# Half of the slots' sums of squares moved from ScalarE to VectorE's statistics, with one pow for each chunk

**Trace summary.** How to read it: one execution, slowest core, us unless ns; L and a number is a source line. 1 busy time by engine, 2 the same in 40 slices (tenths; PEclk the granted TensorE clock), 3 DMA queues, 4 the chain that set the end, 5 groups by cost and what they waited for, 6 DMA issues and landing times.

```text
span 691.8 us, 11800 instructions
## 1 busy us (share of the span) xinstructions
PE 616.2 (89%) x4212; PEld 538.2 (78%) x4212; DVE 451.8 (65%) x1067; ACT 372.3 (54%) x944; POOL 290.0 (42%) x286
## 2 busy tenths in 40 slices
PE   1467999999999999898888888889899999999997
PEld 1356887888788788777878777757788999999997
DVE  6698998899889888667765655355676333333334
ACT  1676766666676667346655787553575322222220
POOL 5885676667666755545745221222000011111110
PEclk9988999999999999999999999999999999999999
DMA  5600010001000000000000100152300699999973
GB/s 130 175 2 2 1 64 11 1 2 63 11 2 1 7 0 1 1 0 1 1 1 19 51 2 1 59 141 109 149 2 2 169 296 312 319 323 312 328 242 109
DMA packets 24066, 59.23 MB, mean 86 GB/s; under 512 B 5496, under 2 KB 13040, under 8 KB 24008
## 3 DMA queue, kind: packets, MB, share of 16 engines
q1 hardware_dynamic: 19616, 53.70, 24.1%
q0 software_dynamic: 4128, 4.57, 3.0%
q10 hardware_dynamic: 264, 0.20, 0.1%
HBM read 53.70 MB, written 1.57 MB: 80 GB/s over the span
## 4 chain that ended last, share of the span: by engine, by line
PE 56%; DVE 19%; ACT 9%; POOL 7%; issue 6%; DMA 2%; SPq 0%; DVEq 0%; ACTq 0%; POOLq 0%
PE mm L184 12%; PE mm L1781 8%; PE op L1799 7%; PE mm L1787 5%; PE op L184 5%; DVE uc L799 4%; PE mm L949 4%; ACT xn L395 2%; PE tp L896 2%; POOL nb L268 1%; PE op L1767 1%; DVE YN L1530 1%; DVE hs L843 1%; PE op L1769 1%; DVE sl2T L1605 1%
## 5 line engine op out<-in xcount | busy, mean ns | idle before, releaser
L1396 POOL DMA_DIRECT2D oall<-osb x30 | 20.8, 694 | 174.7 <-DVE osb L1618 174.7
L1626 DVE SCALAR_TENSOR_TENSOR ac<-mm,b1b,gl 128x128 f32<-128x128 f32 x128 | 36.0, 344 | 87.7 <-ACT gl L1493 87.7
L799 DVE SCALAR_TENSOR_TENSOR uc<-u,pc,uc 128x512 f32<-128x512 f32 (+1 forms) x96 | 77.9, 825 | 18.1 <-ACT uc L530 15.9
L1493 ACT ACTIVATE gl<-mm,b1b 128x128 f32<-128x128 f32 x128 | 36.5, 367 | 97.7 <-PE mm L1787 97.7
L395 ACT ACTIVATE xn<-X,nb,rs 128x192 f32<-128x192 f32 x80 | 37.3, 538 | 62.3 <-POOL nb L268 62.3
L184 PE MATMUL mm<-uchi,whi_z 128*128 128x512 f32 (+1 forms) x160 | 66.2, 414 | 5.2 <-ACT dec L569 5.2
L184 PE MATMUL mm<-uchi,wlo_z 128*128 128x512 f32 (+1 forms) x160 | 63.7, 398 | 0.0
L1781 PE MATMUL mm<-sl2T,w1b 128*128 128x128 f32 x512 | 62.5, 275 | 0.0
L1781 PEld LDWEIGHTS mm<-sl2T,w1b 128*128 128x128 f32 x512 | 61.2, 192 | 0.3
L306 POOL TENSOR_TENSOR sglo<-sig,sghi 128x512 fp32r<-128x512 f32 x16 | 23.6, 1478 | 65.5 <-ACT sghi L545 65.4
L1799 PE MATMUL op<-w2b,ac 128*128 128x192 f32 x256 | 50.2, 339 | 0.2 <-DVE ac L1626 0.2
(11 more groups left out here) (287 smaller groups left out, 1691.1 us busy)
## 6 DMA issues: line engine op xcount, KB each, us to landing
w1b<-w SPq DMA_DIRECT2D x32, 768.0 KB, 8.7
w2b<-w SPq DMA_DIRECT2D x32, 384.0 KB, 4.8
wsl<-wsl SPq DMA_DIRECT2D x8, 576.0 KB
b2b<-b SPq DMA_DIRECT2D x32, 96.0 KB, 6.9
oall<-osb POOLq DMA_DIRECT2D x30, 96.0 KB, 7.4
wst_z<-wz SPq DMA_DIRECT2D x4, 576.0 KB, 4.4
wst_u<-wu SPq DMA_DIRECT2D x4, 384.0 KB, 3.6
out<-X SPq DMA_DIRECT2D x8, 192.0 KB, 2.3
```

The lines of the kernel that those rows point to most:

```text
L799: dv.scalar_tensor_tensor(out=o, in0=u[r, p, h, :, k:k + S], scalar=pc[r, l, h, W1 + k - 1:W1 + k], in1=o, op0=ALU.mult, op1=ALU.add).then ...
L1493: ac.activation(gl[:, n % 2, c, :], MM[2 * (n % 2) + 1][:, c * P:(c + 1) * P], ACT.Gelu_apprx_tanh, bias=b1b[:, k, HID // P + c:HID // P + ...
L1626: dv.scalar_tensor_tensor(out=ac2[:, n % 2, c, :], in0=MM[2 * (n % 2)][:, c * P:(c + 1) * P], scalar=b1b[:, k, c:c + 1], in1=gl[:, n % 2, ...
```

**Old kernel.**

| what | value |
|---|---|
| time, median of 3 runs | 697.78 us (696.03 to 698.3) |
| profiled execution: time, span | 693.57 us, 691.8 us |
| busy, share of the span | PE 89%, DVE 65%, ACT 54%, POOL 42% |
| dispatch in the span | from about 380 to 441.6 us, four chunks |

**Reference program.**

```python
logits1 = jnp.einsum('bGgd,esd->bGges', xg, phi)        # groups of 64 tokens, 128 slots
disp1 = jax.nn.softmax(logits1, axis=2)
comb1 = jax.nn.softmax(logits1.reshape(b, G, g, E1 * S1), -1)
slots = jnp.einsum('bGgd,bGges->bGesd', xg, disp1)
yn = _l2norm(slots) * scale * gamma2[None, None, :, None, :]    # _l2norm: t * rsqrt(sum(t*t) + 1e-6)
means = yn.reshape(b, G, E1, m, ns, d).mean(axis=4)
```

**Patch.** ScalarE squares only the first two banks (groups 0 to 3 of a chunk). VectorE takes mean and variance of groups 4 to 7 with bn_stats and bn_aggr, and makes the scaled sum of squares from them in four small dependent operations. There is one V2 and one pow for each chunk, over all eight columns, and V2 now stands ahead of the next chunk's max_disp in VectorE's order.

```diff
@@ GpSimd
                 for a in range(NC):
-                    for c in range(2):
-                        cs = slice(4 * c, 4 * c + 4)
-                        pl.wait_ge(s["v2_ok"], 2 * a + c + 1)
-                        pl.tensor_tensor(sm1[:, a % 2, P2, cs], sm1[:, a % 2, V2, cs], mhalf[:, 0:4], ALU.pow).then_inc(s["pow_ok"], 1)
+                    pl.wait_ge(s["v2_ok"], a + 1)
+                    pl.tensor_tensor(sm1[:, a % 2, P2, :], sm1[:, a % 2, V2, :], mhalf[:, 0:8], ALU.pow).then_inc(s["pow_ok"], 1)
                     if a + 2 < NC:
                         gain(pl, a + 2)
@@ ScalarE
-                    for t in range(TPC):
+                    for t in range(2):
                         ac.wait_ge(s["f_sl"], TPC * a + t + 1)
                         if t == 0:
                             ac.wait_ge(s["f_z"], a + 1)
                         for g in range(2):
                             n = 2 * t + g
-                            if TPC * a + t or g:
-                                ac.wait_ge(s["sq_ok"], 8 * a + n)
+                            if a or n:
+                                ac.wait_ge(s["sq_ok"], 4 * a + n)
                             ac.activation(sq[:], SL[t][:, g * D:(g + 1) * D], ACT.Square, scale=sm1[:, a % 2, RZ, n:n + 1],
                                           accum_out=sm1[:, a % 2, SS, n:n + 1]).then_inc(s["sq_ok"], 1)
@@ VectorE
+        def start(ins):
+
+            ins.then_inc(ts["dv_ch"], 1)
+            keep["chain"][0] += 1
+
+        def wait_all(dv):
+            dv.wait_ge(ts["dv_ch"], keep["chain"][0])
...
                     def gains(c):
 
                         cs = slice(4 * c, 4 * c + 4)
-                        dv.wait_ge(s["pow_ok"], 2 * a + c + 1)
+                        dv.wait_ge(s["pow_ok"], a + 1)
...
+                    def squares(t):
+
+                        dv.wait_ge(s["f_sl"], TPC * a + t + 1)
+                        dv.wait_ge(s["f_z"], a + 1)
+                        for g in range(2):
+                            start(dv.bn_stats(st1[:, 2 * (t - 2) + g, :], SL[t][:, g * D:(g + 1) * D]))
+
+                    squares(2)
+                    squares(3)
+                    wait_all(dv)
+                    for n in range(4):
+                        start(dv.bn_aggr(mv1[:, n, :], st1[:, n, :]))
+                    wait_all(dv)
+                    ss, rz = sm1[:, p, SS, 4:8], sm1[:, p, RZ, 4:8]
+                    link(dv.tensor_tensor(ss, mv1[:, :, 0], mv1[:, :, 0], ALU.mult))
+                    link(dv.tensor_tensor(ss, ss, mv1[:, :, 1], ALU.add))
+                    link(dv.scalar_tensor_tensor(out=ss, in0=ss, scalar=float(D), in1=rz, op0=ALU.mult, op1=ALU.mult))
+                    link(dv.tensor_tensor(ss, ss, rz, ALU.mult))
+                    dv.wait_ge(s["sq_ok"], 4 * a + 4)
+                    dv.tensor_scalar(sm1[:, p, V2, :], sm1[:, p, SS, :], EL2, None, ALU.add).then_inc(s["v2_ok"], 1)
                     if a + 1 < NC:
                         max_disp(dv, a + 1)
-                    for c in range(2):
-                        dv.wait_ge(s["sq_ok"], 8 * a + 4 * c + 4)
-                        cs = slice(4 * c, 4 * c + 4)
-                        dv.tensor_scalar(sm1[:, p, V2, cs], sm1[:, p, SS, cs], EL2, None, ALU.add).then_inc(s["v2_ok"], 1)
                     gains(0)
                     gains(1)
```

More of the change, by code:

```diff
@@ L1129, in mixture @@
         sq = sb("sq", [P, D])
+        st1 = sb("st1", [P, 4, 6])
+        mv1 = sb("mv1", [P, 4, 2])
         sm1 = sb("sm1", [P, 2, 10, 8])
@@ L1376, in _ @@
                 for e in range(E1N):
-                    pl.wait_ge(s["v2_ok"], 2 * NC + e + 1)
+                    pl.wait_ge(s["v2_ok"], NC + e + 1)
                     if e >= 2:
@@ L1435, in _ @@
                         if e >= 2:
-                            ac.wait_ge(s["v2_ok"], 2 * NC + e - 1)
+                            ac.wait_ge(s["v2_ok"], NC + e - 1)
                         if e == 0:
@@ L1440, in _ @@
                             if e or q:
-                                ac.wait_ge(s["sq_ok"], 8 * NC + E2N * e + q)
+                                ac.wait_ge(s["sq_ok"], 4 * NC + E2N * e + q)
                             ac.activation(sq2[:], MM[m + q // 2][:, (q % 2) * D:(q % 2 + 1) * D], ACT.Square,
@@ L1511, in _ @@
                     if a >= 2:
-                        dv.wait_ge(s["sq_ok"], 8 * (a - 1))
+                        dv.wait_ge(s["sq_ok"], 4 * (a - 1))
                     dv.reciprocal(sm1[:, p, RZ, :], sm1[:, p, ZD, :]).then_inc(s["f_z"], 1)
@@ L1557, in _ @@
                     p, m = e % 2, 2 * (e % 2)
-                    dv.wait_ge(s["sq_ok"], 8 * NC + E2N * (e + 1))
+                    dv.wait_ge(s["sq_ok"], 4 * NC + E2N * (e + 1))
                     dv.tensor_scalar(sm2[:, p, 0], sm2[:, p, 2], EL2, None, ALU.add).then_inc(s["v2_ok"], 1)
@@ L1561, in _ @@
                         copy_query(e - 1)
-                    dv.wait_ge(s["pow_ok"], 2 * NC + e + 1)
+                    dv.wait_ge(s["pow_ok"], NC + e + 1)
                     for q in range(E2N):
```

**Outcome.** Change in run time: +0.33%.

The changed kernel takes 698.70 us (median of 20 runs, 696.18 to 701.18) against 696.16 us for the kernel before, run beside it (median of 20, 692.70 to 698.90). The ratio of the two sets of runs, taken by their means, is 1.0033, with a 95% interval from 1.0017 to 1.0049: slower by a third of a per cent, about 2.3 us.

A forecast was written before the change was run, and what follows sets the result against it. Dispatch was taken as a chain of short dependent steps, bound by when the first YN starts, with the second group right behind. Chunk terms 1.1 + 0.35 + 0.65 - 0.4 made 1.7 us slower: 699.3 us, from 696.8 to 701.6.

The forecast's parts named there:

- The last chunk: Dispatch's last chunk: first half's gains wait for the second half's sums and the longer pow; YN starts about 1.1 us later.
- Pow of eight columns: GpSimd's pow in each dispatch chunk: 1.6 us for eight columns, estimated from 0.55 for one and 1.01 for four.
- The other side: Pow hardly grows from four columns to eight: 0.6 us back per chunk, 0.7 us faster, 697.1 us; faster given 0.12.
- Chunk 2: Third chunk of dispatch: the first YN comes 0.65 us later by the last chunk's steps, and 0.65 us is lost.
- Chunks 0 and 1: Dispatch's first two chunks: 0 loses 0.35 us, its second group sparing a pow wait; 1 gains 0.4 us from earlier squares.
- The sum: All four chunks of dispatch: 1.1 + 0.35 + 0.65 - 0.4 = 1.7 us slower.
- nothing later absorbs the loss: Behind dispatch: no later stretch of the kernel wins back any of the 1.7 us.

**Why the prediction was right, and where its sum was short.**

The main cause, shown: the grouping makes the kernel slower. (YN are the normed slots of a chunk, eight writes in two halves; the gains are the factors that VectorE makes from pow's results, by one small operation for each half, just ahead of YN.) The first half's gains wait for the second half's sums and then for a pow of eight columns, 1.64 us instead of 1.01, and nothing runs under it that the chunk needs. With two pows of four columns in place of the one, and VectorE's statistics kept, the kernel took 1.0003 times the time before (0.9986 to 1.0021); with the grouping alone, on ScalarE's squares, it took 1.0130 times (1.0109 to 1.0152); with both, as changed, 1.0033 (1.0017 to 1.0049). So the statistics are a help under the grouping, which costs more than they give back; with two pows, all V2 behind the last sum, they are worth about nothing.

- **The direction and the size of the time.** The prediction said slower by 1.7 us within dispatch, 699.3 us, and gave 0.58 to a time that stays the same and 0.30 to a slower one. Measured were 698.70 us against 696.16 of the kernel before, and by the ratio about 2.3 us of loss, or 0.33%, with an interval that does not reach 1. That 698.70 lies below 699.3, though the loss was larger than forecast, is luck: the forecast was counted from 697.78 us, the median of three runs, which lay 1.6 us above the 696.16 of twenty. (697.78 and 1.7 make 699.5 and not 699.3.)
- **The last chunk: right.** It was said that V2 of the first half had run its pow under ScalarE's other squares, and that YN would start 1.1 us later without that. It started 1.11 us later (7.63 us after VectorE's second copy to DT began, 6.52 before), and the chunk became 1.12 us longer. With two pows behind the last sum YN started 7.01 us after the same copy, so the wide pow is 0.62 us of it; with the first half's V2 also put ahead of the aggregates it started after 5.80, so the overlap that was given up is worth 1.21 us, and the earlier sums had made up for part of it.
- **Pow of eight columns: right.** 1.6 us was read off a line through one column (0.55) and four columns (1.01); it took 1.64. The other side, that pow hardly grows with columns, was what would have made the kernel faster, by 0.7 us; it did not hold.
- **Chunk 2: about right.** 0.65 us were forecast, 0.55 measured. Statistics, aggregates and the four linked operations took what the same operations took elsewhere in the kernel, 0.2 us from one linked operation to the next.
- **Chunks 0 and 1: a term was missing.** A loss of 0.35 us and a gain of 0.4 us were forecast, a loss of 0.93 and of 0.05 measured: 1.03 us too little in sum. The term that was missing is GpSimd's product for a later chunk: the forecast took the small operation that makes the gains to last as long in every chunk, and gave its meeting with the product no price. In the kernel before the first instance came ahead of the product (389.09 against 390.00 us in chunk 0). With one pow a chunk the product begins as the pow ends, 0.07 us ahead of that operation, which then lasts 0.54 us, and 0.30 for the second half. With the product held back until the fifth YN, they lasted 0.16 and 0.15, and the fifth YN came 0.52 us earlier in both chunks. The Trainium skill (SBUF — State Buffer, section "Who interferes with whom") says that a VectorE instruction with two inputs in SBUF contends with a GpSimd instruction that reads SBUF. The trace agrees: the gains' operation has both inputs in SBUF and grew from 0.16 to 0.54 us, and the writing of YN, with one of its inputs in PSUM, took 1.39 us for four with the product beside it and without it. But pow has its inputs in SBUF as well, and beside a running pow of four columns the gains' operation stayed at 0.16 us, which that rule alone would not give; there the measurement decides. The kernel before had paid the price once in chunk 0 (0.56 us at 390.60), and the forecast read it as something else: it gave 0.4 us back there, since the second half would no longer wait for a second pow. That pow had ended at 390.03, 0.57 us before the operation began; the second half's YN was late by the product.
- **A quarter of a microsecond in chunk 0 goes with TensorE's clock, which the forecast left out.** Of the 0.93 us, 0.67 are there when the fifth YN starts. The rest appears behind it: TensorE waited 1.53 us for YN and then took 2.45 us for eight passes that took 1.33 before; the mean granted clock from 392 to 400 us was about 0.8, a mixture of its two levels (1.2 and 2.4 GHz). With the product held back the wait was 1.16 us, the clock stayed at 1.00, and the chunk was 0.77 us shorter, 0.52 of it at YN. With the grouping on ScalarE's squares TensorE waited 2.17 to 2.56 us in the four chunks, and its eight passes took 2.45 us in each; the granted clock fell to 0.50 in chunk 0. That a longer wait by itself drops the clock is not shown: in the changed kernel's last chunk TensorE waited 1.81 us and kept it, where it had lost it after 1.53.
- **The sum.** Dispatch grew by 2.65 us in the traces. With the product held back it was 60.52 us, so 1.28 us are the collision with what followed it, and 1.37 are the pow and the lost overlap, less what the earlier sums give, where 1.7 were forecast; by chunks 0.16, -0.46, 0.55 and 1.12 us, where the forecast had 0.35, -0.4, 0.65 and 1.1. That nothing later absorbs the loss holds up to the last pow of the experts, which starts 33.44 us behind dispatch's last copy in both traces. After that the changed kernel's trace is 0.61 us shorter: from 44 to 50 us behind that copy TensorE's granted clock was 1.00, and 0.72 in the trace of before. What set it is open; it was 1.00 with the grouping alone too, and 0.72 with two pows.

**What to carry to other kernels.**

Two short operations merged into one longer one can lose an overlap: look in the trace at what ran under the first of the two, and price the merged one by its own size, not as one of the old. When work moves in an engine's order, look at what that engine starts next, and at who reads the same memory at that moment. Where the span of two traces differs, compare stretches by their own length before the difference is given to the change.

**What the hardware showed that was not expected.**

- A pow on GpSimd did not slow the gains' operation beside it: 0.16 us at 437.67 us, in the kernel with two pows, while the second ran until 438.61. The product of 128x192 elements on the same engine more than tripled it (0.54 us).
- The sums of half the slots take VectorE about as long as ScalarE: 2.5 us from the first of four statistics (1.28 us together) over four aggregates (0.38) to the end of the four dependent operations (0.2 from one to the next), where ScalarE needed about 0.57 us for each square with its accumulator, and 2.3 us for four. The gain is that both engines work side by side: all eight sums were ready 0.72 us earlier in the last chunk.
- TensorE's granted clock differed between two traces in a stretch ahead of the change, in code that is the same in both: 0.71 from 320 to 330 us in the changed kernel's trace and 1.00 in that of before. The first chunk of dispatch came 3.86 us later in the changed kernel's trace, and 2.55 us of that arose between 312 and 340 us.
